# Mixing channels in float16 instead of float32 from step 4 on, in a fused FFN kernel, with the scaled tables in DRAM and the outputs moved into the next step

## The chip, the cores and the metric

The kernel runs on one core of a Trainium2 chip. The metric is the device time of one execution in microseconds, lower is better. The kernel before takes 171.5 us (median of 3 executions, 171.41 to 172.2).

## What is computed

`x` is 128 x 32 x 512 (batch, channel, feature). Each batch element picks one of 16 tables of 32 x 32 by its condition; the table mixes the channels, an FFN with a low-rank second branch follows, and x is added:

```python
def _L0_cond_ref(x, condition, weights):
    W = weights[condition]
    return jnp.einsum('bct,bcd->bdt', x, W)

def _L0_ffn_ref(x, W, b, A, B, p_scores):
    z = jnp.einsum('bsd,od->bso', x, W) + b
    u = jnp.einsum('bsd,edr->ebsr', x, A)
    m = jnp.einsum('ebsr,ero,e->bso', u, B, p_scores)
    norm_z = jnp.linalg.norm(z, axis=-1, keepdims=True)
    norm_m = jnp.linalg.norm(m, axis=-1, keepdims=True)
    gamma = jnp.minimum(0.5 * norm_z / (norm_m + 1e-06), 1.0)
    return z + gamma * m

x = x + _L0_ffn_ref(_L0_cond_ref(x, itok_B_0_15, L0_cond_weights), L0_ffn_W, L0_ffn_b, L0_ffn_A, L0_ffn_B, L0_ffn_p_scores)
```

## The kernel before

The 4096 rows (batch times channel) of 512 features are cut into 32 tiles of 128 rows; a tile holds 4 batch elements. A step handles two tiles, j = 0 and 1, so there are 16 steps, 0 to 15. `pairs` writes steps 0 and 1 out, loops over pairs for steps 2 to 13, and writes 14 and 15 out. Every engine has its own program with explicit waits, in the order in which it is written.

In step s TensorE does, for the two tiles: `product_z(0)` (12 products of 512 columns: four feature chunks k, each as hi*hi, lo*hi, hi*lo), `product_u` (12 products of 256 columns for both tiles), `product_z(1)` (12 again), then for step s + 1 `mix_channels(0)`, then `product_m(0)` (3 products of 512 columns), `mix_channels(1)`, `product_m(1)`. From step 2 on (`FIRST_HALF`) z, u and m work on float16 pairs: a high part and the rest, both scaled by powers of two. The mixing (L864) is in float32: four products of 128 columns for each tile, x's chunk as the weights and `mix` as what is streamed; the trace shows each of these four as two.

The scale of the next step comes from a bound on x. ScalarE squares x of step s + 1 and sums it (L487, `x_sum`), GpSimd casts the sums (L384), TensorE sums over a block (`bound_next`, L929, a product of two columns after the first chunk of `product_z(1)`), VectorE turns the exponent into `k_now` (L733) and `r_now` (L736). GpSimd multiplies the gathered table row by `r_now` (L369) and spreads it to a block diagonal of 128 x 128 (L376); that is `mix`. The table rows are gathered two steps ahead by an indirect DMA (L357, 32 floats for each partition).

ScalarE casts the mixed tile to its high part (`ht_hi`, L437), VectorE subtracts it for the low part (`ht_lo`, L568); z and u of the next step wait for both. VectorE adds the bias (`z_sb`, L753), forms gamma (`m_eps` L764, `m_recip` L771, `gam_open` L775, `gam` L780) and the output (L792); ScalarE squares z and m (L495, L500) and takes the `root` (L511); GpSimd adds x to z (`resid`, L399). In the kernel before all of step s's outputs are written ahead of step s + 1's `add_bias`. SyncE loads x two steps ahead, into the set that the residual of step s has freed (two sets, `resid_done[j]`), and stores the outputs.

## Time and profile before

| what | value |
|---|---|
| median of 3 executions | 171.5 us |
| the profiled execution itself | 171.84 us |
| its span, first to last instruction | 170.0 us |
| TensorE busy | 160.6 us, 94% |
| VectorE busy | 109.1 us, 64% |
| ScalarE busy | 98.3 us, 58% |
| GpSimd busy | 100.0 us, 59% |
| DMA, mean rate | 113 GB/s |
| granted TensorE clock, mean | 0.989 |

The profiled execution lies 0.34 us above the median, and 1.84 us of it lie outside the span. Matmuls overlap in the records, so a matmul's own duration is its latency; what it costs in a stream is the distance from one start to the next. In the page's chain of waits TensorE has 74% of the span.

### The profile page before, as it was taken

How to read it: one execution, taken by the hardware profiler on the slowest of the kernel's cores; microseconds unless marked ns; L12 is line 12 of the kernel's file. 1: busy time of each engine (PE TensorE's matmuls, PEld its weight loads, DVE VectorE, ACT ScalarE, POOL GpSimd, SP SyncE). 2: the span in 40 equal slices, each digit the busy share in tenths (PEclk: the TensorE clock that was granted, in tenths of full speed). 3: DMA queues.
4: the chain of work that ended last, by engine and by line, in shares of the span. 5: the costliest groups of instructions: out<-in, count | busy, mean ns of one | idle time of the engine just before them, and what ended most of it. 6: DMA issues, size and time to landing. Idle time of an engine off the chain costs nothing.

```text
span 170.0 us, 3600 instructions
## 1 busy us (share of the span) xinstructions
PE 160.6 (94%) x966; PEld 103.9 (61%) x966; DVE 109.1 (64%) x273; ACT 98.3 (58%) x277; POOL 100.0 (59%) x175
## 2 busy tenths in 40 slices
PE   7899999999899999999999999999999999999940
PEld 2588887555575756565575756565576756566510
DVE  6778799856557484665657474665747474665664
ACT  4785996537375454738466464738465463747260
POOL 3543719768292957748393956748393856745220
PEclk9999999999999999999999999999999999999995
DMA  5854230515325042433425042433315053430303
GB/s 176 272 155 135 92 133 2 189 68 128 130 62 192 3 156 96 129 125 93 162 55 195 5 149 106 127 127 109 146 47 189 18 135 120 127 127 4 123 0 123
DMA packets 12000, 19.25 MB, mean 113 GB/s; under 512 B 1785, under 2 KB 3162, under 8 KB 11994
## 3 DMA queue, kind: packets, MB, share of 16 engines
q1 hardware_dynamic: 9930, 17.50, 31.1%
q10 hardware_dynamic: 1104, 1.18, 2.3%
q0 software_dynamic: 960, 0.49, 1.2%
q8 instruction: 3, 0.05, 0.1%
q14 instruction: 3, 0.02, 0.0%
HBM read 10.78 MB, written 8.39 MB: 113 GB/s over the span
## 4 chain that ended last, share of the span: by engine, by line
PE 74%; DMA 7%; DVE 6%; POOL 4%; issue 4%; ACT 1%; SPq 1%; POOLq 0%; DVEq 0%; ACTq 0%
PE h_ps L864 14%; PE z_ps L957 13%; PE z_ps L959 13%; PE z_ps L961 13%; DMA x_sb<-in_x 7%; PE m_ps L999 3%; PE m_ps L998 3%; PE m_ps L997 3%; PE u_ps L985 3%; PE u_ps L984 3%; PE u_ps L986 3%; POOL resid L399 2%; POOL scaled_row L369 1%; DVE ht_lo L571 1%; DVE gam_open L775 1%
## 5 line engine op out<-in xcount | busy, mean ns | idle before, releaser
L399 POOL TENSOR_TENSOR resid<-z_sb,x_sb 128x512 f32<-128x512 f32 x32 | 40.7, 1292 | 12.2 <-DVE z_sb L753 7.9
L957 PE MATMUL z_ps<-w_hi,ht_hi 128*128 128x512 f16 (+1 forms) x124 | 47.2, 381 | 0.0
L961 PE MATMUL z_ps<-w_hi,ht_lo 128*128 128x512 f16 (+1 forms) x124 | 47.2, 380 | 0.0
L959 PE MATMUL z_ps<-w_lo,ht_hi 128*128 128x512 f16 (+1 forms) x124 | 47.2, 380 | 0.0
L437 ACT CAST ht_hi<-h_ps 128x512 f16<-128x512 f32 (+1 forms) x32 | 18.7, 585 | 32.7 <-PE h_ps L864 32.7
L864 PEld LDWEIGHTS h_ps<-mix,x_sb 128*128 128x128 f32 x256 | 33.2, 191 | 5.6 <-issue 0.9
L864 PE MATMUL h_ps<-mix,x_sb 128*128 128x128 f32 x256 | 34.1, 276 | 0.8 <-DMA x_sb<-in_x 0.7
L568 DVE TENSOR_TENSOR ht_lo<-h_ps,ht_hi 128x512 f16<-128x512 f32 x28 | 19.4, 692 | 22.8 <-ACT ht_hi L437 22.8
L357 POOL DMA_INDIRECT mix_row<-in_cond_w,index_now x28 | 27.7, 989 | 6.3 <-issue 5.0
L753 DVE SCALAR_TENSOR_TENSOR z_sb<-z_ps,back,bias_all 128x512 f32<-128x512 f32 x28 | 20.9, 746 | 11.7 <-PE z_ps L961 11.7
L487 ACT ACTIVATE x_squares<-x_sb 128x512 f32<-128x512 f32 x28 | 17.6, 629 | 15.2 <-DMA x_sb<-in_x 15.2
L495 ACT ACTIVATE z_squares<-z_sb 128x512 f32<-128x512 f32 x32 | 20.2, 631 | 9.1 <-DVE z_sb L753 7.5
L792 DVE SCALAR_TENSOR_TENSOR out_sb<-m_ps,gam,resid 128x512 f32<-128x512 f32 x31 | 22.0, 747 | 1.7
L961 PEld LDWEIGHTS z_ps<-w_hi,ht_lo 128*128 128x128 f16 (+1 forms) x124 | 13.2, 106 | 13.7
L957 PEld LDWEIGHTS z_ps<-w_hi,ht_hi 128*128 128x128 f16 (+1 forms) x124 | 13.2, 107 | 12.1 <-issue 0.3
L500 ACT ACTIVATE m_squares<-m_ps 128x512 f32<-128x512 f32 x32 | 18.9, 592 | 1.5 <-PE m_ps L999 1.4
L959 PEld LDWEIGHTS z_ps<-w_lo,ht_hi 128*128 128x128 f16 (+1 forms) x124 | 13.2, 106 | 10.5
L369 POOL TENSOR_TENSOR scaled_row<-mix_row,r_now 128x32 f32<-128x32 f32 x28 | 7.4, 265 | 18.5 <-DVE r_now L736 18.5
L986 PE MATMUL u_ps<-ht_hi,a_lo 128*128 128x256 f16 (+1 forms) x60 | 16.4, 273 | 0.0
L985 PE MATMUL u_ps<-ht_lo,a_hi 128*128 128x256 f16 (+1 forms) x60 | 16.4, 273 | 0.0
L984 PE MATMUL u_ps<-ht_hi,a_hi 128*128 128x256 f16 (+1 forms) x60 | 16.4, 273 | 0.0
L376 POOL TENSOR_TENSOR mix<-own_block,scaled_row 128x128 f32<-128x128 f32 x28 | 13.3, 476 | 2.7 <-POOL scaled_row L369 0.9
(128 smaller groups left out, 195.8 us busy)
## 6 DMA issues: line engine op xcount, KB each, us to landing
x_sb<-in_x SPq DMA_DIRECT2D x32, 256.0 KB, 2.7
out<-out_sb SPq DMA_DIRECT2D x31, 256.0 KB, 2.0
w_raw<-in_w_t ACTq DMA_DIRECT2D x3, 256.0 KB, 3.2
mix_row<-in_cond_w,index_now POOLq DMA_INDIRECT x28, 2.7
a_raw<-in_a_t ACTq DMA_DIRECT2D x1, 256.0 KB, 6.9
w_raw<-in_w_t SPq DMA_DIRECT2D x1, 256.0 KB, 6.1
bias_all<-in_bias SPq DMA_DIRECT2D x1, 256.0 KB, 4.4
b_raw<-in_b_lora SPq DMA_DIRECT2D x1, 256.0 KB, 4.6
```

Source lines behind the costliest of these rows:

```text
L357: nc.gpsimd.indirect_dma_start(out=mix_row[par][j][:, :], out_offset=None, in_=mix_rows, in_offset=bass.IndirectOffsetOnAxis(ap=index, axi ...
L399: nc.gpsimd.tensor_tensor(resid[j][:, :], z_sb[j][:, :], x_sb[par][j][:, :], ALU.add)\
L495: nc.scalar.activation(z_squares[j][:, :], z_sb[j][:, :], ACT.Square, accum_out=sumsq[:, 0, j:j + 1]).then_inc(z_squared[j], 1)
L753: nc.vector.scalar_tensor_tensor(out=z_sb[j][:, :], in0=z_ps[j][:, :], scalar=back[par][:, 0, j:j + 1], in1=bias_all[:, :], op0=ALU.mult, ...
L792: nc.vector.scalar_tensor_tensor(out=out_sb[j][:, :], in0=m_ps[j][:, :], scalar=gam[:, j:j + 1], in1=resid[j][:, :], op0=ALU.mult, op1=ALU ...
L864: last = nc.tensor.matmul(h_ps[j][:, k, :], x_sb[par][j][:, k * P:(k + 1) * P], mix[j][:, :, :], start=True, stop=True)
L957: nc.tensor.matmul(z_ps[j][:, :], h_hi[:, k, rows_j], wt_hi[:, k, :], start=(k == 0), stop=False)
L959: nc.tensor.matmul(z_ps[j][:, :], h_hi[:, k, rows_j], wt_lo[:, k, :], start=False, stop=False)
L961: last = nc.tensor.matmul(z_ps[j][:, :], h_lo[:, k, rows_j], wt_hi[:, k, :], start=False, stop=(k == K - 1))
L984: nc.tensor.matmul(u_ps[:, :], at_hi[:, k, :], h_hi[:, k, :], start=(k == 0), stop=False)
L985: nc.tensor.matmul(u_ps[:, :], at_hi[:, k, :], h_lo[:, k, :], start=False, stop=False)
L986: last = nc.tensor.matmul(u_ps[:, :], at_lo[:, k, :], h_hi[:, k, :], start=False, stop=(k == K - 1))
```

## The change

- `mix_half`: from step 4 on the mixing is in float16. x is scaled by `r_now` and split into `x16_hi` (ScalarE) and `x16_lo` (VectorE), and each chunk takes three products of 128 columns (`mix_channels16`) in place of one in float32: 12 for each tile. The scaling and spreading on GpSimd fall away for these steps.
- The block-diagonal float16 table, high and low, of 4 x 512 rows of 256 numbers (1 MB), is built once: GpSimd clears `spread` at the end of step 0, ScalarE writes the high parts in step 1, VectorE the low parts in step 2 (four instructions), SyncE stores it to DRAM in step 2 (four DMAs of 256 KB), and GpSimd waits for these ahead of the gathers for step 4. A gather then brings 512 bytes for each partition, directly what TensorE streams.
- Four sets of x in place of two: the load of x for step s + 2 waits for the residual of step s - 2 alone.
- From step 3 on (`FIRST_OUT_LATE`), step 14 the last, gamma and the outputs of a step are written in VectorE's program of the next step, around its `add_bias(0)`; ScalarE squares z's second tile behind the second cast. Residuals have two sets.
- GpSimd's `residual(0)` waits for `x16_lo` of the second tile.
- The bound product stands two products earlier in `product_z(1)`.
- `a_raw` is loaded from SyncE's queue behind the last w chunk, not from ScalarE's.
- `quads` in place of `pairs`: steps 0 to 3 written out, 4 to 11 in a loop of four steps, 12 to 15 written out.

```diff
 FIRST_HALF = 2
+FIRST_MIX16 = 4
+FIRST_OUT_LATE = 3
+X_SETS = 4
...
+        def out_late(s):
+            return not isinstance(s, int) or FIRST_OUT_LATE <= s < steps - 1
...
+        def quads(eng, step):
+            for q in range(X_SETS):
+                step(q, 0, q, True, True)
+            with eng.Fori(1, steps // X_SETS - 1) as quad:
+                for q in range(X_SETS):
+                    step(X_SETS * quad + q, quad, q, True, True)
+            last = steps // X_SETS - 1
+            for q in range(X_SETS):
+                step(X_SETS * last + q, last, q, q < X_SETS - 1, q < X_SETS - 2)
...
+            sp.dma_start(a_raw[:, :, :], a_t.rearrange("(k p) r -> p k r", p=P)).then_inc(a_in, 16)
...
                     for j in range(TILES):
-                        sp.wait_ge(resid_done[j], s + 1)
-                        load_x(s + 2, par, j)
+                        if later(s):
+                            sp.wait_ge(resid_done[j], s - 1)
+                        load_x(s + 2, (q + 2) % X_SETS, j)
+                if isinstance(s, int) and s == FIRST_MIX16 - 2:
+                    sp.wait_ge(spread_hi_done, 1)
+                    sp.wait_ge(spread_lo_done, nbatch)
+                    for n in range(nbatch):
+                        at = slice(n * mix_rows.shape[0], (n + 1) * mix_rows.shape[0])
+                        sp.dma_start(table16[at, :].rearrange("(p i) d -> p (i d)", i=per_row),
+                                     spread16[:, n * per_row * 2 * P:(n + 1) * per_row * 2 * P])\
+                            .then_inc(table16_in, 16)
...
+            def gather16(par, j, index):
+                nc.gpsimd.indirect_dma_start(
+                    out=mix16[par][j][:, :, :, :].rearrange("p h n c -> p (h n c)"), out_offset=None, in_=table16,
+                    in_offset=bass.IndirectOffsetOnAxis(ap=index, axis=0),
+                ).then_inc(mix16_in[par][j], 16)
...
+                    if later(s):
+                        pool.wait_ge(out_done[j], s - 1)
+                    pool.wait_ge(x_in[q][j], 16 * quad + 16)
+                    nc.gpsimd.tensor_tensor(resid[par][j][:, :], z_sb[j][:, :], x_sb[q][j][:, :], ALU.add)\
...
-                    if has_next:
-                        spread_next(s, pair, par, j)
+                    if has_next and not mix_half(s + 1):
+                        spread_next(s, par, j)
                     if has_after_next:
-                        take_index(s + 2, j)
+                        take_index(s + 2, par, j)
+                if has_next and mix_half(s + 1):
+                    pool.wait_ge(x16_lo_done[TILES - 1], s - (FIRST_MIX16 - 2))
                 residual(0)
...
-                        pool.wait_ge(mix_done[j], s + 1)
+                        if mix_half(s + 2):
+                            pool.wait_ge(h_done[j], s + 1)
+                        else:
+                            pool.wait_ge(mix_done[j], s + 1)
...
                 if has_after_next:
+                    if isinstance(s, int) and s == FIRST_MIX16 - 2:
+                        pool.wait_ge(table16_in, 16 * nbatch)
                     for j in range(TILES):
-                        gather(par, j, index_now[j][:, 0:1])
-            pairs(pool, step)
+                        if mix_half(s + 2):
+                            gather16(par, j, index_now[par][j][:, 0:1])
+                        else:
+                            gather(par, j, index_now[par][j][:, 0:1])
+                if isinstance(s, int) and s == 0:
+                    nc.gpsimd.memset(spread[:, :], 0.0).then_inc(spread_zeroed, 1)
...
+                else:
+                    nc.scalar.copy(to[:, :, j * P:(j + 1) * P], h_ps[j][:, :, :]).then_inc(ht_hi_done[j], 1)
...
                 load_w(k)
...
+            def split_lines16():
+                act.wait_ge(spread_zeroed, 1)
+                nc.scalar.activation(spread_own[:, :, :, 0, 0:chan],
+                                     lines[:, :, :].unsqueeze(1).to_broadcast([P, nbatch, per_row, chan]),
+                                     ACT.Copy, scale=up_all[:, 1:2].bitcast(F32)).then_inc(spread_hi_done, 1)
...
+                def split_x(j):
+                    act.wait_ge(r_now_done, s)
+                    act.wait_ge(h_done[j], s + 1)
+                    nc.scalar.activation(x16_hi[j][:, :], x_sb[next_q][j][:, :], ACT.Copy,
+                                         scale=r_now[1 - par][:, j:j + 1].bitcast(F32)).then_inc(x16_hi_done[j], 1)
...
@@ -529,20 +623,31 @@
                 if not has_next:
                     split_u()
                 square_z(0)
+                if has_next and mix_half(s + 1):
+                    split_x(0)
                 if has_next:
                     split_u()
+                if has_next and mix_half(s + 1):
+                    split_x(1)
...
                 if isinstance(s, int) and s == 1:
                     split_w16(K - 1)
+                    split_lines16()
                 if has_next:
                     split_ht(0, s + 1)
-                    square_z(1)
-                    square_m(0)
-                    split_ht(1, s + 1)
+                    if out_late(s):
+                        square_m(0)
+                        split_ht(1, s + 1)
+                        square_z(1)
+                    else:
+                        square_z(1)
+                        square_m(0)
+                        split_ht(1, s + 1)
                     square_m(1)
                     all_roots()
...
-                if in_half(s):
+                if mix_half(s):
+                    nc.vector.scalar_tensor_tensor(out=ht16_lo[:, :, at], in0=h_ps[j][:, :, :], scalar=2.0 ** -16,
+                                                   in1=ht16_hi[:, :, at], op0=ALU.mult, op1=ALU.subtract)\
+                        .then_inc(ht_lo_done[j], 1)
...
+                dve.wait_ge(eps_base_done, 1)
+                nc.vector.tensor_scalar(eps16_base[:, :], eps_base[:, :], up_all[:, 1:2].bitcast(F32), 2.0 ** -16,
+                                        ALU.mult, ALU.mult).then_inc(eps16_base_done, 1)
...
-                nc.vector.tensor_scalar(r_now[1 - par][:, :], k_now[:, :], r_base[:, 0:1], -1.0,
+                if not mix_half(s + 1):
+                    nc.vector.tensor_scalar(r_rows[:, :], k_now[:, :], r_base[:, 0:1], -1.0,
+                                            ALU.subtract, ALU.mult).then_inc(r_rows_done, 1)
+                nc.vector.tensor_scalar(r_now[1 - par][:, :], k_now[:, :], float(200 * ONE_BIT), -1.0,
...
+            def split_lines16():
+                dve.wait_ge(spread_hi_done, 1)
+                for n in range(nbatch):
+                    nc.vector.scalar_tensor_tensor(out=spread_own[:, n, :, 1, 0:chan], in0=lines[:, :, :],
+                                                   scalar=up_all[:, 1:2].bitcast(F32),
+                                                   in1=spread_own[:, n, :, 0, 0:chan],
+                                                   op0=ALU.mult, op1=ALU.subtract).then_inc(spread_lo_done, 1)
...
+                def split_x(j):
+                    dve.wait_ge(x16_hi_done[j], s - (FIRST_MIX16 - 2))
+                    nc.vector.scalar_tensor_tensor(out=x16_lo[j][:, :], in0=x_sb[next_q][j][:, :],
+                                                   scalar=r_now[1 - par][:, j:j + 1].bitcast(F32),
+                                                   in1=x16_hi[j][:, :], op0=ALU.mult, op1=ALU.subtract)\
+                        .then_inc(x16_lo_done[j], 1)
...
+                first = isinstance(s, int) and s == 0
+                was = s - 1 if not first and out_late(s - 1) else None
+                if was is not None:
+                    dve.wait_ge(root_done, s)
+                    recip_m(was, every, 1)
+                    gamma(was, every, 1)
                 add_bias(0)
-                if isinstance(s, int) and s == 0:
+                if first:
                     scale_b()
                     sum_a()
+                if was is not None:
+                    output(was, 0)
                 if has_next and in_half(s + 1):
                     next_scales(s, par)
+                if isinstance(s, int) and s == FIRST_MIX16 - 2:
+                    split_lines16()
+                if has_next and was is not None:
+                    output(was, 1)
                 if isinstance(s, int) and s == 1:
                     split_w16(0)
+                if has_next and mix_half(s + 1):
+                    split_x(0)
                 dve.wait_ge(ut_hi_done, s + 1)
...
-                if isinstance(s, int) and s == 0:
+                if not has_next:
+                    output(was, 1)
+                if first:
                     split_b()
                     sum_wb()
+                if has_next and mix_half(s + 1):
+                    split_x(1)
...
+                    if not out_late(s):
+                        dve.wait_ge(root_done, s + 1)
+                        recip_m(s, every, 1)
+                        gamma(s, every, 1)
+                        output(s, 0)
+                        if isinstance(s, int) and s == 1:
+                            split_b16()
+                        output(s, 1)
...
+            def mix_channels16(j, s, loads, par):
+                pe.wait_ge(mix16_in[par][j], 16 * loads)
+                pe.wait_ge(x16_hi_done[j], s - FIRST_MIX16 + 1)
+                pe.wait_ge(x16_lo_done[j], s - FIRST_MIX16 + 1)
+                for k in range(K):
+                    at = slice(k * P, (k + 1) * P)
+                    nc.tensor.matmul(h_ps[j][:, k, :], x16_hi[j][:, at], mix16[par][j][:, 0, :, :],
+                                     start=True, stop=False)
+                    nc.tensor.matmul(h_ps[j][:, k, :], x16_hi[j][:, at], mix16[par][j][:, 1, :, :],
+                                     start=False, stop=False)
+                    last = nc.tensor.matmul(h_ps[j][:, k, :], x16_lo[j][:, at], mix16[par][j][:, 0, :, :],
+                                            start=False, stop=True)
...
                                          start=(k == 0), stop=False)
+                        if j == 1 and k == 0 and has_next and in_half(s + 1):
+                            if isinstance(s, int) and s == 1:
+                                pe.wait_ge(r_base_done, 1)
+                            bound_next(s)
...
-                    product_z(1, range(1))
-                    if in_half(s + 1):
...
-                    product_z(1, range(1, K))
-                    mix_channels(0, s + 1, pair + par, 1 - par)
+                    product_z(1)
+                    mix_next(0)
...
-                    mix_channels(1, s + 1, pair + par, 1 - par)
+                    mix_next(1)
                     product_m(1)
```

VectorE in the loop, from `gamma` of a step on to the next step, as it was (names as in the kernel: `z_sb0` is tile 0's):

```order
L771 RECIPROCAL m_recip<-m_eps 128x2
L775 SCALAR_TENSOR_TENSOR gam_open<-root,m_recip 128x2
L780 TENSOR_TENSOR gam<-gam_open,back0 128x2
L274 REGISTER_ALU
L792 SCALAR_TENSOR_TENSOR out_sb0<-m_ps0,gam,resid0 128x512
L792 SCALAR_TENSOR_TENSOR out_sb1<-m_ps1,gam,resid1 128x512
L753 SCALAR_TENSOR_TENSOR z_sb0<-z_ps0,back1,bias_all 128x512
L733 TENSOR_SCALAR k_now<-small_ps 128x2
L736 TENSOR_SCALAR r_now0<-k_now,r_base 128x2
L806 SCALAR_TENSOR_TENSOR ut16_lo<-u_ps,ut16_hi 128x256
L740 TENSOR_TENSOR back0<-k_now,out_base 128x4
L753 SCALAR_TENSOR_TENSOR z_sb1<-z_ps1,back1,bias_all 128x512
```

and now, in the loop too:

```order
L923 TENSOR_TENSOR gam<-gam_open,back0 128x2
L893 SCALAR_TENSOR_TENSOR z_sb0<-z_ps0,back1,bias_all 128x512
L305 REGISTER_ALU
L935 SCALAR_TENSOR_TENSOR out_sb0<-m_ps0,gam,resid0_0 128x512
L852 TENSOR_SCALAR k_now<-small_ps 128x2
L858 TENSOR_SCALAR r_now0<-k_now 128x2
L935 SCALAR_TENSOR_TENSOR out_sb1<-m_ps1,gam,resid0_1 128x512
L881 SCALAR_TENSOR_TENSOR x16_lo0<-x_sb2_0,r_now0,x16_hi0 128x512
L964 SCALAR_TENSOR_TENSOR ut16_lo<-u_ps,ut16_hi 128x256
L881 SCALAR_TENSOR_TENSOR x16_lo1<-x_sb2_1,r_now0,x16_hi1 128x512
L862 TENSOR_TENSOR back0<-k_now,out_base 128x4
L893 SCALAR_TENSOR_TENSOR z_sb1<-z_ps1,back1,bias_all 128x512
```

The two outputs stood together ahead of `add_bias(0)`; now the first stands behind it, the second behind `r_now`, and x's low parts are new, one on each side of `ut_lo`.

GpSimd, one step of the loop as it was:

```order
L369 TENSOR_TENSOR scaled_row0<-mix_row0_0,r_now0 128x32
L376 TENSOR_TENSOR mix0<-own_block,scaled_row0 128x128
L353 ISA
L353 COPY index_now0<-mix_index 128x1
L369 TENSOR_TENSOR scaled_row1<-mix_row0_1,r_now0 128x32
L376 TENSOR_TENSOR mix1<-own_block,scaled_row1 128x128
L353 ISA
L353 COPY index_now1<-mix_index 128x1
L399 TENSOR_TENSOR resid0<-z_sb0,x_sb1_0 128x512
L399 TENSOR_TENSOR resid1<-z_sb1,x_sb1_1 128x512
L357 DMA mix_row1_0<-in_cond_w,index_now0 128x32
L357 DMA mix_row1_1<-in_cond_w,index_now1 128x32
```

and now:

```order
L443 TENSOR_TENSOR x_sum_bf<-x_sum 128x2
L406 ISA
L406 COPY index_now0_0<-mix_index16 128x1
L406 ISA
L406 COPY index_now0_1<-mix_index16 128x1
L461 TENSOR_TENSOR resid0_0<-z_sb0,x_sb2_0 128x512
L461 TENSOR_TENSOR resid0_1<-z_sb1,x_sb2_1 128x512
L416 DMA mix16_0_0<-mix16_table,index_now0_0 128x256
L416 DMA mix16_0_1<-mix16_table,index_now0_1 128x256
```

The four instructions that scale and spread the table rows are gone, so the sums' cast is followed by the index copies, the residuals and the gathers, now of 256 numbers.

TensorE around the bound product, in `product_z(1)`, as it was:

```order
L986 MATMUL u_ps<-ht16_hi,a16_lo 128x256
L957 MATMUL z_ps1<-w16_hi,ht16_hi 128x512
L959 MATMUL z_ps1<-w16_lo,ht16_hi 128x512
L961 MATMUL z_ps1<-w16_hi,ht16_lo 128x512
L925 REGISTER_ALU
L929 MATMUL small_ps<-x_sum_bf,own_bf 128x2
L957 MATMUL z_ps1<-w16_hi,ht16_hi 128x512
```

and now:

```order
L1169 MATMUL u_ps<-ht16_hi,a16_lo 128x256
L1136 MATMUL z_ps1<-w16_hi,ht16_hi 128x512
L1107 MATMUL small_ps<-x_sum_bf,own_bf 128x2
L1142 MATMUL z_ps1<-w16_lo,ht16_hi 128x512
L1144 MATMUL z_ps1<-w16_hi,ht16_lo 128x512
```

The bound product (`small_ps`) went from behind the third product of the chunk to behind the first.

## Rows read from the trace of the kernel before

**Rows 1.** Whole stretch from 75 to 155 us in one row: us, then busy us (x instructions) of each engine, PEclk, DMA share, GB/s
```profile
75.00:155.00 80.00, 80.00 (x497) 51.21 (x496) 47.80 (x114) 45.75 (x133) 53.27 (x93) 1.00 0.33 108
```

**Rows 2.** TensorE in order of time, step 9: start us, us, engine, line, operation, operands, count, idle before
```profile
97.83 0.38 PE L957 MATMUL z_ps<-w_hi,ht_hi 128*128 128x512 f16 x1
...
100.42 0.27 PE L984 MATMUL u_ps<-ht_hi,a_hi 128*128 128x256 f16 x1
...
101.73 0.38 PE L957 MATMUL z_ps<-w_hi,ht_hi 128*128 128x512 f16 x1
...
102.38 0.17 PE L929 MATMUL small_ps<-x_sum_bf,own_bf 128*128 128x2 bf16 x1
...
104.34 1.05 PE L864 MATMUL h_ps<-mix,x_sb 128*128 128x128 f32 x8
105.23 0.38 PE L997 MATMUL m_ps<-b_hi,ut_hi 128*128 128x512 f16 x1
...
107.42 0.38 PE L957 MATMUL z_ps<-w_hi,ht_hi 128*128 128x512 f16 x1
```

**Rows 3.** TensorE in order of time at the program's start, its three kinds of short products
```profile
2.63 0.28 PE L884 MATMUL small_ps<-cond_bf,block_rows 1*128 1x32 bf16 x4
2.84 1.89 PE L888 MATMUL z_ps<-warm 128*128 128x512 bf16 x4
4.69 0.48 PE L895 MATMUL m_ps<-line_parts,choice 128*128 128x96 bf16 x4
```

**Rows 4.** Groups by line and shape, weight loads of z: busy us, mean ns of one | idle
```profile
L957 PEld LDWEIGHTS z_ps<-w_hi,ht_hi 128*128 128x128 f16 x112 | 10.9, 98 | 11.7 <-issue 0.3
```

**Rows 5.** TensorE in order of time, the bound product of steps 2 and 3
```profile
34.60 0.16 PE L929 MATMUL small_ps<-x_sum_bf,own_bf 128*128 128x2 bf16 x1 [0.26 <-POOL x_sum_bf L384]
...
44.83 0.16 PE L929 MATMUL small_ps<-x_sum_bf,own_bf 128*128 128x2 bf16 x1 [0.48 <-POOL x_sum_bf L384]
```

**Rows 6.** ScalarE in order of time, start of the program and step 9
```profile
7.40 0.62 ACT L431 CAST w_hi<-w_raw 128x512 fp32r<-128x512 f32 x1 [1.00 <-DMA w_raw<-in_w_t]
...
98.83 0.20 ACT L511 ACTIVATE root<-sumsq 128x4 f32<-128x4 f32 x1
99.43 0.63 ACT L487 ACTIVATE x_squares<-x_sb 128x512 f32<-128x512 f32 x1 [0.40 <-DMA x_sb<-in_x]
```

**Rows 7.** VectorE in order of time, step 9
```profile
99.07 0.22 DVE L764 SCALAR_TENSOR_TENSOR m_eps<-r_now,eps_base,root 128x2 f32<-128x2 f32 x1 [0.24 <-ACT root L511]
...
100.01 1.41 DVE L792 SCALAR_TENSOR_TENSOR out_sb<-m_ps,gam,resid 128x512 f32<-128x512 f32 x2
101.34 0.74 DVE L753 SCALAR_TENSOR_TENSOR z_sb<-z_ps,back,bias_all 128x512 f32<-128x512 f32 x1
...
102.78 0.23 DVE L736 TENSOR_SCALAR r_now<-k_now,r_base 128x2 int32<-128x2 int32 x1
```

**Rows 8.** GpSimd in order of time, step 9
```profile
101.49 0.20 POOL L384 TENSOR_TENSOR x_sum_bf<-x_sum 128x2 bf16<-128x2 f32 x1 [1.20 <-ACT x_squares L487]
...
104.90 2.50 POOL L399 TENSOR_TENSOR resid<-z_sb,x_sb 128x512 f32<-128x512 f32 x2
107.55 1.02 POOL L357 DMA_INDIRECT mix_row<-in_cond_w,index_now  x1
108.88 0.96 POOL L357 DMA_INDIRECT mix_row<-in_cond_w,index_now  x1 [0.30 <-issue]
```

**Rows 9.** Groups by line and shape, operations nearest to the new ones
```profile
L715 DVE SCALAR_TENSOR_TENSOR w_lo<-w_raw,up_all,w_hi 128x512 f16<-128x512 f32 x4 | 3.2, 814 | 0.0
...
L472 ACT ACTIVATE w_hi<-w_raw,up_all 128x512 f16<-128x512 f32 x4 | 2.7, 712 | 0.0
...
L346 POOL MEMSET own_block<- 128x128 f32 x1 | 0.2, 195 | 0.0
```

**Rows 10.** Page, DMA issues: operands, queue, count, KB each, median us to landing
```profile
x_sb<-in_x SPq DMA_DIRECT2D x32, 256.0 KB, 2.7
out<-out_sb SPq DMA_DIRECT2D x31, 256.0 KB, 2.0
```

207 lines of the change are left out of this document (124 added, 83 removed).

## The prediction

> **What bounds the kernel now.** I read the shares of busy time first, then TensorE in order of time, then what each idle piece waited for, and last the other engines in the same step. From 75 to 155 us TensorE is busy all 80 us, at a granted clock of 1.00 [rows 1]; no other engine passes 54. One step (step 9) runs from 97.83 to 107.42, 9.59 us, with no idle time in between [rows 2]. Its parts are read as distances between starts: z of one tile 100.42 - 97.83 = 2.59 (12 products, 0.216 each), u 101.73 - 100.42 = 1.31 (12 products, 0.109 each), mixing one tile 105.23 - 104.34 = 0.89. So a step is twice 2.59, 1.31, twice 0.89, six times 0.216 and 0.02 for the bound: TensorE sets the pace of the steady steps, and only shorter TensorE work or removed stalls shorten them. Stalls are in steps 2 and 3, at the bound product: 0.26 and 0.48 of idle time behind GpSimd's cast [rows 5]; adding the 0.16 by which a product's record (0.38) outlasts its slot (0.216), TensorE loses 0.42 and 0.64. That cast waits for squares which wait for x (ScalarE's squares wait for a DMA even in step 9 [rows 6]), and x waits for the residual that frees its set.
>
> **The mixing itself.** From 0.109 for 256 columns and 0.216 for 512, a column costs 0.107 / 256 = 0.42 ns and a product 2 ns beside it, so 128 columns in float16 should take 0.056 us. Twelve of them are 0.67 in place of 0.89: 0.22 for a tile, and 24 tiles (mixing for steps 4 to 15, done in steps 3 to 14) give **5.3 us**. This needs a weight load to fit behind 128 columns. One load's own record lasts 98 ns [rows 4], but records overlap. The program's start has narrower products: four of 32 columns, each with a load of 128 columns of weights (of one row), start (0.28 - 0.19) / 3 = 0.03 us apart, 0.19 being the length of one, and four of 96 columns with full loads (0.48 - 0.24) / 3 = 0.08 apart, while 512 columns take (1.89 - 0.63) / 3 = 0.42, the 1.2 GHz level [rows 3]. 96 columns at that level are 0.08: the load costs nothing there, at half the pace. So the load fits in 0.08 surely, in 0.03 by the one-row case. I bound the product between 0.056 and 0.098 and take 0.056, since the full 128-row loads at half clock are nearest and show no excess.
>
> The Trainium skill ("TensorE: Matmul & The Clock Gate", Back-to-back issue gap) says that a stream of load and product with 128 columns sustains about 81 ns each. By that page a tile would take 0.97 us, more than the 0.89 of now. The rows of 96 columns speak against it; what it would do as a mechanism is the first rival.
>
> **Does the rest keep up?** A step would be 9.59 - 0.44 = 9.15 us. I follow it from its first z product (time 0). z of tile 0 ends at 2.59, u at 3.90, the bound product is due at 4.12 (one z product later; it was due at 4.55), its mixing at 6.50, m at 7.17 and 7.84 to 8.50 the same for tile 1.
> - ScalarE: two squares of x, each some 0.65 by its record of 0.63, follow `root`. `root` stood 1.0 us into the step [rows 6]; now a square of z, as long, stands behind the second cast, so 1.7. Squares end at 3.0 to 3.1, the cast (0.20) [rows 8] at 3.3: 0.8 ahead of the bound product, if x is there.
> - VectorE: gamma takes 0.94 from `m_eps` to the outputs (99.07 to 100.01) [rows 7], so 1.85 to 2.8, just in time for `add_bias(0)`, which is free at 2.8; the bias addition and the first output (0.67 to the next start, since two of 0.74 take 1.41) end at 4.15. `r_now` starts 0.40 behind the bound product (102.38 to 102.78) and takes 0.23 [rows 2, 7]: 4.75. ScalarE scales x: the nearest is w's high part, 0.71 [rows 9]: 5.5. VectorE subtracts: 0.81 on the mean for w's low part [rows 9], 0.74 for the bias addition of the same size [rows 7]; with 0.74, 6.25. Tile 0's mixing is due at 6.50, so this chain has **0.25 us** to spare; the second output lies inside it (4.7 to 5.4), beside ScalarE. Tile 1's low part ends at 7.3, due 7.84.
> - The low parts of h: z's bias for tile 1 at 7.3 to 8.05, then another 0.74, ready at 8.8 where z is due at 9.15.
> - GpSimd loses scaling and spreading, but the residuals begin at 7.3 and take 2.50 for two, the gathers end (109.84 - 107.40) 2.45 later [rows 8], at 12.3, or 3.1 into the next step: just ahead of the cast at 3.1.
>
> All covers hold, with 0.25 to 0.8 us. The two new pieces of 0.7 us on VectorE and the two on ScalarE therefore cost nothing; if a cover goes, it is the chain from the bound product to tile 0's low part that is late.
>
> Step 15 mixes nothing; step 14's two outputs (0.67 each) now lie in it, behind its first bias addition and behind `ut_lo`, while TensorE has 1.9 us or more of z products to do: nothing counted.
>
> **x four sets deep, and the earlier squares.** The stalls of steps 2 and 3 (0.42 + 0.64 = **1.06 us**) go: x of step 3 is asked for in step 1. What is next there: GpSimd's gathers, then the cast, ready about 0.1 us ahead of the bound product. From step 3 on, though, SyncE must issue the late outputs first: they are ready at 4.2 and 5.4, x is asked for at 6 and 6.5, and the squares want it at 10.9 and 11.5. With 2.7 us to landing, and 2.0 for a store [rows 10], it is there by 9.2, or 11.2 if the stores (also 256 KB each) are paid in full. Nothing counted.
>
> **Building the table.** Clearing 2112 numbers on GpSimd: 0.2 us for 128 [rows 9] bounds it between 0.2 and 3.2. It stands behind the gathers of step 0, where GpSimd has only the cast of step 1 before it; I take the middle, 1.5, and no cost. One activation in step 1 and four small VectorE instructions in step 2 (about 0.8) lie beside z products. Step 3 starts at 44.83 - 0.64 - 4.55 = 39.6 and step 2 ten microseconds earlier [rows 2, 5]; `r_now` of step 2 is ready at 34.5, so the store is asked for at about 36. One store lands 2.0 later [rows 10], 38; at the steady stretch's 108 GB/s [rows 1] 1 MB takes 9.7, 45.7. That rate goes with a DMA share of 0.33, so full use is some 330 GB/s, 1 MB in 3.2, done at about 40.5, which I take, since little else is under way. GpSimd would start its gathers at 39.7 (0.13 into the step, as in step 9 [rows 8]); the cast of step 3 is behind them (2.45) and due at 43.7 (39.6 + 4.12): no cost until 40.9. Cost 0 to 5; I take **0.2**, as it is so near.
>
> **Small things.** `eps16_base` and `r_rows` add one small instruction each to the VectorE chain in steps 0 and 1, 0.22 a piece [rows 7]; mixing waits closely there: **+0.2**. `a_raw` behind the others leaves w's and x's first transfers less company: ScalarE waits 1.00 us for w there [rows 6]. A gain between 0 and 0.8 (256 KB at 330 GB/s); I take **-0.3**.
>
> **Sum.** -5.3 - 1.06 - 0.3 + 0.2 + 0.2 = -6.3. The profiled execution's span of 170.0 becomes 163.7 and its time 171.84 becomes 165.6; it lies 0.34 above the median, so I forecast 165.2 for the median of 171.5. What the measurement can tell from no change is about 0.5%, 0.9 us.
>
> **The rivals.**
> 1. The weight load does not fit. Place: `mix_channels16`. The product then takes what its load takes; it decides from 0.89 / 12 = 0.074 us on. For it: the 98 ns record; against: rows 3. At 0.098 a tile takes 1.18, 24 tiles cost 7.0 and the time is 171.5 + 7.0 - 1.0 = 177.5: slower. By the Trainium skill's 81 ns (same page) it would be 172.4. Chance 0.08.
> 2. The chain from bound to low part, or x behind the late stores, is longer than TensorE's work. Each of steps 4 to 14 then stalls: if four handovers take 0.15 more each, 0.35 a step, 3.9 us; x one microsecond later than its cover, the like. 167 to 170, take 169. For it: covers of 0.25 and a load behind two stores; against: every duration has its own row. Chance 0.20.
> 3. A gather of 512 bytes costs GpSimd more than one of 128. The trace has 0.96 and 1.02 for one size only [rows 8]. The cast comes behind both; beyond 0.4 more for each, TensorE waits at the bound product; at twice the time 1.2 a step, 13 us: 178. Unlikely, as 128 rows are described either way. Chance 0.04.
> 4. The table lands late (44 or 45): +4, 169. Chance 0.06.
>
> **Numbers.** Forecast 0.62, with its own range 163.8 to 167. Time 165.2. Range 163.6 to 169.5: it holds the forecast's case and most of rivals 2 and 4; rivals 1 and 3 are left out. Faster by over 0.5%: 0.62 + 0.20 + 0.06 less a little for larger stalls = 0.86; within: 0.03; slower: 0.11 (rivals 1, 3).
>
> **What would show it.** Right: mixing products start 0.056 apart, steps 5 to 14 last 9.15, TensorE without idle time, no wait at the bound product in steps 2 and 3, gathers near 1.0. Wrong: idle time ahead of the mixing (rival 2), ahead of the bound product (x, gathers, table), or 0.08 and more between mixing products (rival 1).

## The result, and the profile after

| what | before | after |
|---|---|---|
| median, first comparison | 171.65 us (171.41 to 172.2, 4 executions) | 166.79 us (166.59 to 168.26, 4 executions) |
| ratio, 95% interval | | 0.9748 [0.9705, 0.979] |
| ratio in a second comparison | | 0.9786 [0.9739, 0.9832] |
| the profiled execution, its span | 171.84, 170.0 us | 166.89, 164.8 us |
| first z product to the end of the span | 161.25 us | 156.8 us |

The kernel is faster by 4.9 us, where 6.3 were forecast: 166.8 against 165.2, with a range of 163.6 to 169.5. In the tables of this document a median counts every execution, while a ratio leaves out those in a slower state of the chip (three of the six of `both_again` below, whose other three have a median of 166.18).

The page of the kernel after, shares of busy time first:

```profile
PE 155.3 (94%) x1062; PEld 96.9 (59%) x1062; DVE 125.4 (76%) x306; ACT 115.0 (70%) x302; POOL 85.0 (52%) x128
...
L461 POOL TENSOR_TENSOR resid<-z_sb,x_sb 128x512 f32<-128x512 f32 x32 | 40.7, 1292 | 52.5 <-DVE x_lo L881 43.3
...
L416 POOL DMA_INDIRECT mix<-mix_table,index_now x24 | 23.4, 976 | 7.6 <-issue 4.0
...
L881 DVE SCALAR_TENSOR_TENSOR x_lo<-x_sb,r_now,x_hi 128x512 f16<-128x512 f32 x24 | 17.9, 747 | 1.9 <-ACT x_hi L582 0.8
...
L1038 PE MATMUL h_ps<-mix,x_hi 128*128 128x128 f16 x96 | 17.3, 219 | 0.0
```

VectorE went from 64 to 76% and ScalarE from 58 to 70%, both still behind TensorE; a gather of 512 bytes for each partition holds GpSimd for 976 ns, as one of 128 bytes did [rows 8]. GpSimd's idle time behind `x_lo` is the wait that the change adds ahead of the first residual.

TensorE in step 9, its first z product at 95.28 and the next step's at 104.43:

```profile
95.28 0.38 PE L1136 MATMUL z_ps<-w_hi,ht_hi 128*128 128x512 f16 x1
...
99.40 0.17 PE L1107 MATMUL small_ps<-x_sum_bf,own_bf 128*128 128x2 bf16 x1
...
101.80 0.22 PE L1038 MATMUL h_ps<-mix,x_hi 128*128 128x128 f16 x1
101.85 0.22 PE L1040 MATMUL h_ps<-mix,x_hi 128*128 128x128 f16 x1
101.91 0.22 PE L1042 MATMUL h_ps<-mix,x_lo 128*128 128x128 f16 x1
...
102.47 0.38 PE L1180 MATMUL m_ps<-b_hi,ut_hi 128*128 128x512 f16 x1
...
104.43 0.38 PE L1136 MATMUL z_ps<-w_hi,ht_hi 128*128 128x512 f16 x1
```

The step takes 9.15 us where [rows 2] had 9.59. The mixing of a tile is 12 products in 102.47 - 101.80 = 0.67 us, 0.056 each, although every record is 0.22 long: the record is latency. Steps 4 to 14 all take 9.15, with no idle time on TensorE.

The windows view of the same stretch as [rows 1]:

```profile
75.00:155.00 80.00, 80.00 (x587) 47.81 (x585) 60.58 (x140) 58.86 (x155) 42.35 (x57) 1.00 0.36 119
```

TensorE is busy for all 80 us, as before, at a granted clock of 1.00; VectorE has 60.6 of busy time where it had 47.8, ScalarE 58.9 where it had 45.8, GpSimd 42.4 where it had 53.3.

What is left over lies in the first four steps. GpSimd, VectorE and TensorE in order of time in steps 0 and 1:

```profile
20.03 1.89 POOL L494 MEMSET spread<- 128x2112 f32 x1
...
25.84 0.46 POOL L435 TENSOR_TENSOR mix<-own_block,scaled_row 128x128 f32<-128x128 f32 x1
```
```profile
21.21 0.74 DVE L910 TENSOR_SCALAR m_eps<-root 128x2 f32<-128x2 f32 x1
21.99 0.17 DVE L913 RECIPROCAL m_recip<-m_eps 128x2 f32<-128x2 f32 x1
...
22.60 1.41 DVE L935 SCALAR_TENSOR_TENSOR out_sb<-m_ps,gam,resid 128x512 f32<-128x512 f32 x2
23.93 0.68 DVE L897 TENSOR_TENSOR z_sb<-z_ps,bias_all 128x512 f32<-128x512 f32 x1
```
```profile
26.44 1.13 PE L1027 MATMUL h_ps<-mix,x_sb 128*128 128x128 f32 x8 [0.72 <-POOL mix L435]
```

`m_eps`, two numbers for each partition, took 0.74 us where it took 0.16 before the change, and ended at 21.95, as GpSimd's clearing did (21.92). Counted from the first z product, it started 0.27 later than before the change, behind the new instruction for `eps16_base`, and ended 0.85 later. Everything behind it on VectorE came late with it: gamma, the outputs, `z_sb`, the scales; `mix` started 0.94 later, and TensorE waited 0.72. In step 3:

```profile
41.87 1.01 POOL L416 DMA_INDIRECT mix<-mix_table,index_now  x1 [2.35 <-DMA mix_table<-spread]
43.18 0.95 POOL L416 DMA_INDIRECT mix<-mix_table,index_now  x1 [0.30 <-issue]
44.15 0.21 POOL L443 TENSOR_TENSOR x_sum_bf<-x_sum 128x2 bf16<-128x2 f32 x1
```
```profile
44.50 0.16 PE L1107 MATMUL small_ps<-x_sum_bf,own_bf 128*128 128x2 bf16 x1 [0.85 <-POOL x_sum_bf L443]
```

The cast of the sums stands behind two gathers, and these behind the table's landing; the step lost 1.01 us. The ledger between the two profiled spans, from the starts of the first z product in each step:

| piece | before | after | difference |
|---|---|---|---|
| program start to the first z product | 8.75 | 7.98 | -0.77 |
| to step 2's first z product | 20.86 | 21.79 | +0.93 |
| step 2 | 10.03 | 9.60 | -0.43 |
| step 3 | 10.23 | 10.16 | -0.07 |
| steps 4 to 14 | 11 x 9.59 | 11 x 9.15 | -4.84 |
| sum (spans: 170.0 - 164.8 = 5.2) | | | -5.18 |

Step 15 and the end take 14.6 us in both.

### The profile page after: what moved, and what is told of

The parts are those of the page before. It is cut to its first block, busy times and chain, and to the rows that moved or that the text cites. A ratio compares the mean times of both kernels' runs of the same rounds, so it can differ in the third digit from the quotient of the medians.

```text
span 164.8 us, 3675 instructions
## 1 busy us (share of the span) xinstructions
PE 155.3 (94%) x1062; PEld 96.9 (59%) x1062; DVE 125.4 (76%) x306; ACT 115.0 (70%) x302; POOL 85.0 (52%) x128
## 3 DMA queue, kind: packets, MB, share of 16 engines
HBM read 11.96 MB, written 9.44 MB: 130 GB/s over the span
## 4 chain that ended last, share of the span: by engine, by line
PE 84%; DVE 7%; issue 3%; ACT 3%; POOL 1%; DVEq 0%; POOLq 0%; ACTq 0%
PE z_ps L1142 15%; PE z_ps L1144 15%; PE z_ps L1136 14%; PE h_ps L1027 4%; PE m_ps L1182 4%; PE m_ps L1180 4%; PE m_ps L1181 4%; PE u_ps L1167 3%; PE u_ps L1169 3%; PE u_ps L1168 3%; PE h_ps L1038 3%; PE h_ps L1042 3%; PE h_ps L1040 3%; ACT m_squares L593 1%; PE z_ps L1066 1%
## 5 line engine op out<-in xcount | busy, mean ns | idle before, releaser
L416 POOL DMA_INDIRECT mix<-mix_table,index_now x24 | 23.4, 976 | 7.6 <-issue 4.0
L514 ACT ACTIVATE ht_hi<-h_ps 128x512 f16<-128x512 f32 x24 | 14.3, 597 | 12.7 <-PE h_ps L1042 12.7
L935 DVE SCALAR_TENSOR_TENSOR out_sb<-m_ps,gam,resid 128x512 f32<-128x512 f32 x31 | 23.0, 747 | 0.1
L673 DVE SCALAR_TENSOR_TENSOR ht_lo<-h_ps,ht_hi 128x512 f16<-128x512 f32 x24 | 16.6, 692 | 8.2 <-ACT ht_hi L514 7.5
L582 ACT ACTIVATE x_hi<-x_sb,r_now 128x512 f16<-128x512 f32 x24 | 17.2, 716 | 5.2 <-DVE r_now L858 5.2
L881 DVE SCALAR_TENSOR_TENSOR x_lo<-x_sb,r_now,x_hi 128x512 f16<-128x512 f32 x24 | 17.9, 747 | 1.9 <-ACT x_hi L582 0.8
L1038 PE MATMUL h_ps<-mix,x_hi 128*128 128x128 f16 x96 | 17.3, 219 | 0.0
L1040 PE MATMUL h_ps<-mix,x_hi 128*128 128x128 f16 x96 | 17.3, 219 | 0.0
L1042 PE MATMUL h_ps<-mix,x_lo 128*128 128x128 f16 x96 | 17.3, 219 | 0.0
```

Of the source, the lines that this page charges most:

```text
L416: nc.gpsimd.indirect_dma_start(out=mix16[par][j][:, :, :, :].rearrange("p h n c -> p (h n c)"), out_offset=None, in_=table16, in_offset=ba ...
L935: nc.vector.scalar_tensor_tensor(out=out_sb[j][:, :], in0=m_ps[j][:, :], scalar=gam[:, j:j + 1], in1=resid[par if t is s else 1 - par][j][ ...
L1038: nc.tensor.matmul(h_ps[j][:, k, :], x16_hi[j][:, at], mix16[par][j][:, 0, :, :], start=True, stop=False)
L1040: nc.tensor.matmul(h_ps[j][:, k, :], x16_hi[j][:, at], mix16[par][j][:, 1, :, :], start=False, stop=False)
L1042: last = nc.tensor.matmul(h_ps[j][:, k, :], x16_lo[j][:, at], mix16[par][j][:, 0, :, :], start=False, stop=True)
```

## The experiments

Each variant is the changed kernel with one or two edits. The start of the program differs from one execution to the next, so beside the time stands the stretch from the first z product to the end of the span.

| variant | median us | ratio to before | first z | from there | to step 2 | step 3 |
|---|---|---|---|---|---|---|
| changed kernel | 166.79 | 0.9748 | 7.98 | 156.8 | 21.79 | 10.16 |
| again | 167.53 | 0.9786 | 8.68 | 155.9 | 21.76 | 9.33 |
| clear_mid | 166.06 | 0.9698 | 8.38 | 155.2 | 20.98 | 9.39 |
| clear_start | 165.92 | 0.9675 | 7.99 | 155.2 | 20.95 | 9.33 |
| cast_first | 166.67 | 0.97 | 8.57 | 156.8 | 21.80 | 10.15 |
| bound_back | 170.08 | 0.9898 | 9.25 | 160.7 | 21.70 | 10.87 |
| mix32 | 171.62 | 1.0007 | 8.54 | 161.3 | 21.70 | 9.77 |
| x_late | 183.32 | 1.0683 | 7.80 | 172.9 | 22.46 | 15.49 |
| resid_free | 169.98 | 0.9924 | 8.80 | 158.4 | 21.72 | 10.02 |
| out_own | 173.80 | 1.0135 | 8.88 | 164.1 | 21.71 | 11.13 |
| clear_start_cast_first | 166.05 | 0.9684 | 8.24 | 155.3 | 21.13 | 9.30 |
| both_again, the same | 167.70 | 0.9692 | 8.99 | 155.1 | 20.99 | 9.26 |
| a_back | 168.17 | 0.9804 | 8.63 | 156.5 | 21.81 | 9.76 |

### Is the mixing the gain?

```diff
         def mix_half(s):
-            return not isinstance(s, int) or s >= FIRST_MIX16
+            return False
```

> The change with its mixing left in float32 in every step; x's four sets, the late outputs, the table's building and the wait for it stay. If the float16 products are the gain and nothing else of the steady steps is, each of the 12 steps 3 to 14 takes 2 x (0.89 - 0.67) = 0.44 us more: a period of 9.59 in place of 9.15, and 166.8 + 5.3 = 172.1. If the other edits shorten the steady steps by themselves, the period is below 9.59 and the time below 171. If scaling and spreading on GpSimd no longer fit beside the late outputs, mixing waits for mix and the time is over 173.

The splits of x and the residual's wait for them hang on `mix_half` too and go with it; `spread_next` gets the count of its loads as a number. Measured: 171.62 us, ratio 1.0007 [0.9966, 1.0048], steps 4 to 14 at 9.59 or 9.60. From the first z product on the span is 161.3, and 161.25 before the change: what is left of the change gives nothing measurable by itself. The price per step is as expected. The stretch from the first z product on grew by 4.4 and not by 5.3, since step 3 lost 0.18 here, not 1.01; the start was 0.56 later in this execution.

### The clearing

In `clear_start` the clearing goes ahead of GpSimd's first two gathers, in `clear_mid` right behind them; both lie ahead of step 0 in its program.

```diff
+            pool.wait_ge(block_set, nbatch)
+            nc.gpsimd.memset(spread[:, :], 0.0).then_inc(spread_zeroed, 1)
             def take_index(s, par, j):
...
-                if isinstance(s, int) and s == 0:
-                    nc.gpsimd.memset(spread[:, :], 0.0).then_inc(spread_zeroed, 1)
```

> Edit: the same clearing ahead of GpSimd's first two gathers, where it was idle from 2.4 to 5.4 us. Theory: as good as the other place, span 164.2, if VectorE's instructions there do not meet it; rival: VectorE's small float32 or int32 copies from 2.4 to 4.3 us are held up as m_eps was, up to 1.9 us, the choice of the first tables is late and the first mixing with it, and the span is 165 to 166.

> Edit: GpSimd clears the 2112 numbers of spread between its first two gathers and the wait for mix_index16, where it was idle for 3.4 us, not at the end of step 0. Theory (clearing holds up VectorE: m_eps of step 0 lasted 0.74 us, until the clearing ended, in place of 0.17): m_eps is 0.17 again, the wait of TensorE for GpSimd's mix in step 1 (0.72 of idle time) falls to about 0.15, span 164.8 - 0.6 = 164.2. Rival (the new small instructions and the earlier start of TensorE alone make that wait): the wait stays at 0.6 or more and the span at 164.8.

Measured: 165.92 (ratio [0.9645, 0.9705]) and 166.06 ([0.9656, 0.974]). VectorE of `clear_start`, in order of time:

```profile
20.96 0.16 DVE L911 TENSOR_SCALAR m_eps<-root 128x2 f32<-128x2 f32 x1
21.16 0.17 DVE L914 RECIPROCAL m_recip<-m_eps 128x2 f32<-128x2 f32 x1
```

`m_eps` is back at 0.16, the wait ahead of `mix` is gone, and the stretch to step 2 is 0.84 and 0.81 shorter. The rival of `clear_start` did not come: while its clearing runs, from 2.41 to 4.27, VectorE has only `tensor_tensor` instructions, and they take as long as in the changed kernel.

Not all of the 0.84 is `m_eps`. A small instruction earlier in step 0 was held as well, by a gather. First the changed kernel (GpSimd, VectorE), then `clear_start`:

```profile
17.77 1.02 POOL L410 DMA_INDIRECT mix_row<-in_cond_w,index_now  x1
```
```profile
18.34 0.41 DVE L808 TENSOR_SCALAR up_all<-k_all 128x4 int32<-128x4 int32 x1
```
```profile
18.34 0.17 DVE L809 TENSOR_SCALAR up_all<-k_all 128x4 int32<-128x4 int32 x1
```

`up_all` ends 0.98 us behind the start of the gather, and what follows comes 0.25 later. The kernel before the change has the same hold (0.42). In `clear_start` and `clear_mid` the gather fell up to 0.2 later, and `up_all` began 0.35 and 0.44 us into it; where it was held, it began at 0.56 or more. Where the gather falls is chance: one program, run twice, showed it both ways (next section). So what the clearing costs depends on this hold. With it `m_eps` waits 0.58 longer for the clearing's end; without it 0.87, as in `cast_first` (next section), where it starts earlier and ends no sooner:

```profile
21.53 1.03 DVE L912 TENSOR_SCALAR m_eps<-root 128x2 f32<-128x2 f32 x1
```

The small instructions have a price of some 0.35, not of the 0.09 that `clear_start` leaves against before the change: 0.27 at `m_eps` and 0.08 between it and `mix`, of which 0.25 are hidden because this hold is missing. Step 3 was 0.8 shorter as well, which these edits do not explain (below).

### The table's landing, and the cast behind the gathers

`cast_first` issues step 4's gathers in GpSimd's program of step 3, behind its cast (and no longer at the end of step 2's):

```diff
                 if has_next and in_half(s + 1):
                     cast_sums(s)
+                if isinstance(s, int) and s == FIRST_MIX16 - 1:
+                    pool.wait_ge(table16_in, 16 * nbatch)
+                    for j in range(TILES):
+                        gather16(1 - par, j, index_now[1 - par][j][:, 0:1])
```

> Edit: the two gathers for step 4, with their wait for the table in DRAM, stand behind the cast of step 3 in GpSimd's program, not ahead of it. Theory (the bound product of step 3 waits for the cast, the cast for the gathers, the gathers for the table's last store): the cast runs at about 42.0 us, the 0.85 of idle time ahead of the bound product goes, span 164.8 - 1.0 = 163.8, the gathers land ahead of the mixing at 46. Rival 1 (the squares of x or VectorE are late there in any case): idle time stays. Rival 2: the gathers now land late, the idle time moves ahead of the first float16 mixing, span 164.3 to 164.8.

Measured: 166.67. The bound product did not wait, but step 3 was no shorter, 10.15: the second rival holds. GpSimd, then TensorE of this variant:

```profile
42.56 0.20 POOL L443 TENSOR_TENSOR x_sum_bf<-x_sum 128x2 bf16<-128x2 f32 x1 [2.44 <-ACT x_squares L578]
43.37 1.01 POOL L416 DMA_INDIRECT mix<-mix_table,index_now  x1 [0.62 <-DMA mix_table<-spread]
```
```profile
47.34 0.23 PE L1040 MATMUL h_ps<-mix,x_hi 128*128 128x128 f16 x1 [0.68 <-DMA mix<-mix_table,index_now]
```

Here the table's last store landed 43.37 - 36.99 = 6.4 us after the first was issued, and the wait moved to the mixing. In the changed kernel that distance was 41.87 - 36.39 = 5.5 us. (Both are counted to the start of the gather that waits for the table.) Combined with `clear_start`:

> Clearing before step 0 (as in clear_start, 165.92) and, in step 3, GpSimd's cast of the sums ahead of the gathers that wait for the table. From the start of the table's first store to the first gather the executions so far took 4.6 us (four kernels), 5.5 (the changed kernel) or 6.3 to 6.4 (two): the landing varies by itself. Theory: with the cast first, TensorE has no wait at step 3's bound product; the gathers must land by the mixing, 6.5 us into the step. At 4.6 they are issued 1.3 and 2.6 us into the step, land 2.5 later: no wait at all, step 3 takes 9.15 in place of 9.33, and the time is 165.9 - 0.2 = 165.7. At 6.3 they land 1.7 later, about at the mixing: 0.2 of wait. Rival: GpSimd's cast now delays the gathers further, and the time is 166.2 or more.

Measured: 166.05, ratio 0.9684 [0.9652, 0.9715], between the theory (165.7) and the rival (166.2); step 3 took 9.30, not 9.15. The cast starts only 2.59 us into the step, so the gathers go out at 2.93 and 4.26, not at 1.3 and 2.6, and the second tile's mixing waits some 0.13 for the second one. The variant is no better than `clear_start` alone, as both executions shown had little to win. To see what repeats, the changed kernel ran a second time, and so did this variant on the same chip:

> The changed kernel itself, a second time. What belongs to the program should repeat: 21.79 us from the first z product to the first one of step 2 (with the wait behind the clearing), 9.15 for each of steps 4 to 14. What belongs to transfers should not: the first z product anywhere from 7.8 to 9.3, and the table's first store to the first gather from 4.6 to 6.4, so that step 3 takes 9.3 to 11.1. Theory: both fall in these ranges and the median is 166.3 to 167.5. Rival: start 7.98 and 5.48 from store to gather repeat within 0.1, and the differences between kernels were effects of their edits.

> The kernel with the clearing before step 0 and step 3's cast ahead of its gathers, a second time, on the same chip as the changed kernel. Theory: 0.84 us of step 1 and on the mean some 0.7 us of step 3 are saved, so its median is 0.7 to 1.5 below the changed kernel's. Rival: within 0.3 of it, if what is saved comes back as a later start or other waits.

GpSimd of the changed kernel, second time:

```profile
41.70 1.01 POOL L416 DMA_INDIRECT mix<-mix_table,index_now  x1 [1.51 <-DMA mix_table<-spread]
...
43.98 0.21 POOL L443 TENSOR_TENSOR x_sum_bf<-x_sum 128x2 bf16<-128x2 f32 x1
```

The table was stored from 37.07 on, so this time the landing took 4.6 us and step 3 9.33, with the same program. The stretch to step 2 repeated (21.76 and 21.79), as did 9.15; the start (8.68) and the median (167.53) lie at what was expected. In every variant but `x_late` the stores follow the two loads of x for step 4 in the queue by 2.0 us. Over the ten executions of these in which GpSimd waited for the table, the landing took 4.6 to 4.7 us in five executions, 5.1 in `a_back`, 5.5 in the first profile, and 6.3 to 6.4 in three. So the 0.8 that `clear_start` and `clear_mid` won in step 3 is chance of the landing, not an effect of the edit; the saving in step 1 is the edit's, and repeats. What makes a landing slow was not found. The version with both edits measured 0.9684 and 0.9692 [0.9629, 0.9755], the changed kernel 0.9748 and 0.9786: 0.6 to 1.0% better, 1.1 to 1.6 us, though the intervals of either pair still touch; from the first z product on it is 155.1 and 155.3 against 155.9 and 156.8. Its stretch to step 2 was 21.13 and then 20.99: `up_all` took 0.33 and then 0.17.

### How much room has the chain from the bound product?

`bound_back` puts the bound product back behind the third product of the chunk, 0.43 later.

> Edit: the bound product stands behind the third product of the chunk again, 0.43 us later. Theory (the chain bound product, k_now, r_now, x16_hi, x16_lo, mixing has 0.25 us to spare in each step): idle time of 0.43 - 0.25 = 0.15 to 0.2 us ahead of tile 0's mixing in each of steps 3 to 14, 12 steps, span 164.8 + 2.0 = 166.8 (165.9 to 167.4). Rival (the chain has slack in its queues that the sum does not see, or the bound product sits there for another reason): span within 0.3 of 164.8.

Measured: 170.08, ratio 0.9898 [0.9866, 0.993], above the 165.9 to 167.4 expected; a period of 9.44, 0.29 more, in each of steps 4 to 14, and 0.71 more in step 3, where the table took 6.3 us to land. With 0.43 of delay, the room was 0.14, not 0.25. VectorE, then TensorE of this variant:

```profile
103.57 0.17 DVE L858 TENSOR_SCALAR r_now<-k_now 128x2 int32<-128x2 int32 x1
...
104.53 0.75 DVE L881 SCALAR_TENSOR_TENSOR x_lo<-x_sb,r_now,x_hi 128x512 f16<-128x512 f32 x1
```
```profile
105.43 0.22 PE L1038 MATMUL h_ps<-mix,x_hi 128*128 128x128 f16 x1
```

The low part ends at 105.28 and the first product starts at 105.43: a handover of 0.15 between the engines, which the forecast did not count behind the last link. The changed kernel has the same 0.14: `x_lo` ends at 101.51, the mixing starts at 101.80, and 0.15 of that is the handover.

### GpSimd's residual behind x's low part

```diff
-                if has_next and mix_half(s + 1):
-                    pool.wait_ge(x16_lo_done[TILES - 1], s - (FIRST_MIX16 - 2))
```

> GpSimd's first residual no longer waits for x's low part of the second tile. It then runs right behind z_sb, from about 4.6 us into the step to 7.1, beside VectorE's low parts of x (due 5.5 to 7.3). In step 0 of the changed kernel a clearing on GpSimd held a small VectorE instruction for 0.58 us longer than elsewhere. Theory: the two hinder each other, x16_lo takes 1.2 us or more in place of 0.75, the chain's 0.1 to 0.25 us of room is gone, and TensorE waits ahead of the mixing, 0.3 to 1 us a step: 170 to 178. Rival: no hindrance for a tensor_tensor, period 9.15, 166.8 as before.

Measured: 169.98, ratio 0.9924 [0.9892, 0.9956]; of steps 4 to 14 eight take 9.24 or 9.25, the others 9.33, 9.44 and 9.67. The theory had the wrong victim, and that the time lies at the edge of its range is luck: from the first z product on the span is 1.6 us longer, and the rest of the 3.2 in the median is a later start (0.8) and 0.4 outside the span. VectorE by line and shape, first this variant:

```profile
L879 DVE SCALAR_TENSOR_TENSOR x_lo<-x_sb,r_now,x_hi 128x512 f16<-128x512 f32 x24 | 17.9, 747 | 2.3 <-ACT x_hi L580 0.8
L856 DVE TENSOR_SCALAR r_now<-k_now 128x2 int32<-128x2 int32 x14 | 6.4, 459 | 0.4
```

and the changed kernel:

```profile
L858 DVE TENSOR_SCALAR r_now<-k_now 128x2 int32<-128x2 int32 x14 | 2.4, 168 | 0.4
L852 DVE TENSOR_SCALAR k_now<-small_ps 128x2 int32<-128x2 int32 x14 | 2.2, 157 | 2.3 <-PE small_ps L1107 1.1
```

`x_lo` takes 747 ns in both (the residual had ended before it began). What grows is `r_now`, from 168 to 459 ns on the mean, since it starts while the residual runs. In one step (GpSimd, VectorE):

```profile
109.86 1.27 POOL L461 TENSOR_TENSOR resid<-z_sb,x_sb 128x512 f32<-128x512 f32 x1
```
```profile
110.56 0.16 DVE L850 TENSOR_SCALAR k_now<-small_ps 128x2 int32<-128x2 int32 x1
110.75 0.40 DVE L856 TENSOR_SCALAR r_now<-k_now 128x2 int32<-128x2 int32 x1
```

The residual ends at 111.13 and `r_now` at 111.15; `k_now`, which reads the product's result, is untouched beside it. A delay of 0.23 less a room of 0.14 is 0.09, and the period rose by 0.09 to 0.10: the second measurement of the room. The three other steps follow the same sum: `r_now` of 0.48, 0.60 and 0.83 us goes with 9.33, 9.44 and 9.67. The Trainium skill ("SBUF — State Buffer", Who interferes with whom) says that `tensor_scalar` can enter a mode that takes the port pair which VectorE shares with GpSimd, and that whoever comes second waits for the whole instruction; the held instructions here, `up_all`, `m_eps` and `r_now`, are of that kind, with SBUF on both sides, and the trace agrees (it shows the wait, not the port).

### x's sets and the late outputs

`x_late` lets the load of x(s + 2) wait for the residual of step s; `out_own` makes `out_late` false everywhere.

```diff
-                        if later(s):
-                            sp.wait_ge(resid_done[j], s - 1)
+                        sp.wait_ge(resid_done[j], s + 1)
```

> The load of x for step s + 2 waits for the residual of step s, as before the change, with everything else kept. Residuals now end 9.8 us into their step, so x would be asked for then, land 2.8 to 3.1 later at 12.9, that is 3.7 into the next step, where its squares were at 1.7; squares, cast: 4.6 to 4.7, bound product due at 4.12. Theory: a wait of 0.5 to 0.6 us with the handover in each of steps 3 to 14, span + 6 to 8, about 174. Rival: two sets suffice, since the loads would no longer stand behind the stores of outputs: period 9.15 and 167.

Measured: 183.32, ratio 1.0683 [1.0598, 1.0768]. The mechanism held, but the size expected was less than half of what came: from the first z product on the span is 16.1 us longer, where 6 to 8 were expected. Steps 5 to 14 take 9.75 to 10.44, mean 10.06, each with 0.44 to 1.13 of idle time at the bound product (0.91 a step where 0.5 to 0.6 were expected), and more is lost ahead of them: 0.7 in steps 0 and 1, 1.0 in step 2 and, in step 3, 6.3 over 9.15, of which 4.6 at its bound product and 1.7 at its mixing, as the table's stores now stand behind x's late loads in SyncE's queue (41.05 in place of 36.39). ScalarE of this variant, in the step that starts at 95.34:

```profile
97.65 0.63 ACT L575 ACTIVATE x_squares<-x_sb 128x512 f32<-128x512 f32 x1 [0.58 <-DMA x_sb<-in_x]
...
99.40 0.63 ACT L575 ACTIVATE x_squares<-x_sb 128x512 f32<-128x512 f32 x1 [1.03 <-DMA x_sb<-in_x]
```

> All outputs stay in their own step, ahead of the next step's first bias addition, and ScalarE squares z's second tile ahead of the casts, as before the change. Root is then ready 0.7 earlier, 0.9 us into the step, gamma at 1.9, outputs to 3.3, the bias addition to 4.0, the bound product at 4.12 and k_now at 4.33: VectorE is just free. Theory: no wait, period 9.15, 166.8 within 0.5. Rival: the chain is tight enough that k_now and x16_lo come later, TensorE waits 0.2 us or more a step ahead of the mixing, and the time is over 169.

Measured: 173.8, ratio 1.0135 [1.008, 1.019], slower than the kernel before the change; a period of 9.75 to 9.81 in steps 5 to 12, 0.6 more (9.50 in step 4, 9.67 and 9.66 in steps 13 and 14), with 0.20 to 0.50 of idle time ahead of the mixing. Step 3 took 11.13, as the table took 6.4 us to land. The theory fell, the rival holds. VectorE of this variant in the step that starts at 99.92:

```profile
101.70 0.22 DVE L906 SCALAR_TENSOR_TENSOR m_eps<-r_now,eps_base,root 128x2 f32<-128x2 f32 x1 [0.28 <-ACT root L605]
...
102.72 1.41 DVE L935 SCALAR_TENSOR_TENSOR out_sb<-m_ps,gam,resid 128x512 f32<-128x512 f32 x2
104.05 0.74 DVE L893 SCALAR_TENSOR_TENSOR z_sb<-z_ps,back,bias_all 128x512 f32<-128x512 f32 x1
104.71 0.15 DVE L852 TENSOR_SCALAR k_now<-small_ps 128x2 int32<-128x2 int32 x1
...
106.19 0.75 DVE L881 SCALAR_TENSOR_TENSOR x_lo<-x_sb,r_now,x_hi 128x512 f16<-128x512 f32 x1 [1.13 <-ACT x_hi L582]
```

`root` is not earlier (1.54 us into the step, 1.53 in the changed kernel): it waits for m's squares, whatever the order of z's. The outputs then hold the bias addition until 104.05, `k_now` is 0.46 late, and ScalarE squares z's first tile, as late as its bias, just when it should scale x:

```profile
104.82 0.63 ACT L588 ACTIVATE z_squares<-z_sb 128x512 f32<-128x512 f32 x1 [1.94 <-DVE z_sb L893]
...
105.45 0.70 ACT L582 ACTIVATE x_hi<-x_sb,r_now 128x512 f16<-128x512 f32 x1
```

So `x_lo` comes another 0.33 later, and 0.46 + 0.33 - 0.14 of room is 0.65, what this step takes more. Both delays run through the outputs, which stand ahead of the bias addition. The edit also puts the square of z's second tile back ahead of the casts; what that is worth by itself was not measured.

### a_raw's queue

```diff
-            sp.dma_start(a_raw[:, :, :], a_t.rearrange("(k p) r -> p k r", p=P)).then_inc(a_in, 16)
...
+            act.dma_start(a_raw[:, :, :], a_t.rearrange("(k p) r -> p k r", p=P)).then_inc(a_in, 16)
             act.wait_ge(lines_in, 16)
```

> a_raw is loaded on ScalarE's queue again, ahead of its other work, as before the change; all else as changed. If the move is what brought the start forward by 0.77 (first z product 8.75 to 7.98), the first z product is at 8.6 to 8.8 again, with a wait of the first mixing for x; but step 1's wait for the clearing shrinks by as much (GpSimd's clearing ends at a fixed time), so the median stays within 0.3 of 166.8. Rival: the start varies with the transfers whatever the queue (7.98 to 9.25 in the variants so far), and neither number follows.

Measured: 168.17, ratio 0.9804 [0.9772, 0.9835], 1.4 above the 166.8 expected; the first z product at 8.63, as the theory has it. With a_raw on SyncE's queue it came at 7.80 to 9.25 in twelve executions, 8.68 in the changed kernel's second, so the start does not tell the two apart. The step-1 stretch did not shrink (21.81): the clearing stands behind the gathers of step 0 and moves with the start. Whether the load's move is worth anything stays open; the ratio overlaps both of the changed kernel's.

## Why the prediction was right, and where it was not

- **The mixing, -5.3.** Right: 0.67 for a tile, 0.44 a step, and `mix32` gives it back in every step. The load of weights fits behind 128 columns at a granted clock of 1.00, so rival 1 is out. The 81 ns for each pair of load and product that the Trainium skill gives ("TensorE: Matmul & The Clock Gate", Back-to-back issue gap) are not what this trace shows: 12 pairs take 0.66 to 0.68 us in all 24 tiles, 56 ns each.
- **x's four sets, -1.06.** Half right. Step 2's wait went (0.42). Step 3's 0.64 went as a wait for x and came back as a wait for the table.
- **Building the table, +0.2.** The term that was mis-sized. The table was taken as landed at 40.5, 4.5 us behind a start at 36 (3.2 of it 1 MB at the full rate; the sum does not say what the other 1.3 are). The stores started at 36.39 and the landing took 5.5 in the profile and 4.6 to 6.4 over all. The cover "no cost until 40.9" held: the gather at 41.87 is 0.97 past it, the loss was 1.01. This is rival 4's mechanism at a quarter of its price.
- **Clearing "no cost".** The step that failed. Its length was taken as 1.5 and measured 1.89, and these 0.39 count, as the hold lasts until its end; but above all I asked only what waits behind it on GpSimd, and it held an instruction of VectorE that waits for nothing GpSimd makes: `m_eps`, for 0.58 us. Without it the stretch is 0.84 and 0.81 shorter (`clear_start`, `clear_mid`), a gather's hold of 0.25 included.
- **Small instructions, +0.2.** Some 0.35, of the 0.93 that the stretch to step 2 lost.
- **a_raw, -0.3.** The profile's start was 0.77 earlier, but in the second 0.07, and `a_back` does not separate it: a number that the start's own variation hides.
- **The covers.** The four of the steady step held, as forecast, by less: room of 0.14 in place of 0.25, the handover of 0.15 being left out. Rival 2 was close: a delay of 0.23 (`resid_free`) already shows. The parts that the sum priced at nothing in the steady steps are what keeps it away: the bound product two places earlier is worth 0.29 a step, the outputs' place with z's squares 0.6, the four sets some 0.9, the residual's wait 0.1 to 0.5.
- **Gathers (rival 3).** 976 ns for each: out, as expected.

Table and x together were forecast at -0.86 and gave -0.06 in the first profile, the clearing and small instructions +0.2 and gave +0.93, the start -0.3 and gave -0.77: 0.8 + 0.73 - 0.47 = 1.06 us, the whole difference between the forecast span (163.7) and the measured one (164.8). Another 0.25 lies outside the span (2.09, before 1.84).

## What to carry to other kernels

An edit that costs nothing itself may be what lets the main edit pay: here the float16 products earn 0.44 a step only while the bound product, the outputs, x's loads and GpSimd's residual are where they are, each worth 0.1 to 0.9 a step when undone alone. When an instruction is put where "its engine is idle", look also at the neighbour engine in the same microsecond. A transfer on which a fixed order of instructions waits should be priced by its slow landing, and nothing that has another due time should stand behind its wait.

## What was unexpected of the hardware

- A GpSimd instruction held small `tensor_scalar` instructions of VectorE with SBUF operands until its own end: `m_eps` took 0.74 us and not 0.16 beside a clearing of 1.89, `r_now` 459 ns on the mean and not 168 beside the residual. A clearing, which reads nothing, does it too. A gather does it late in its 1.02 us: `up_all`, begun 0.57 into it, lasted 0.41 in place of 0.17; begun 0.54 into it or sooner, it was not held. `k_now` (0.16), which reads the bound product's result from PSUM, was not held beside the same residual.
- The same four stores of 256 KB, 2.0 us behind two loads of 256 KB in their queue, landed 4.6 to 6.4 us after the first issue, in programs that differ in nothing near them.
- From the end of a VectorE instruction to the TensorE product that waits for it: 0.15 us.
